# Causal mask inside the score matmuls instead of selects on the probabilities

### What is the reference?

```python
scores = jnp.einsum('bhqd,bhkd->bhqk', q, k) * scale
causal = jnp.tril(jnp.ones((S, S), dtype=bool))
scores = jnp.where(causal, scores, jnp.finfo(scores.dtype).min)
attn = jax.nn.softmax(scores, axis=-1)
out = jnp.einsum('bhqk,bhkd->bhqd', attn, v)
...
x = x + attention(xn) + ffn(xn)      # xn = layernorm(x)
```

### What does the change do?

Each score slot now begins with four matmuls (two row groups by two halves of the partitions) that write the mask to the diagonal blocks of the tile, with the constants of the maxima pass in exchanged places: the identity as weights and the triangle as moving data. The score matmuls then add to it. GpSimd's selects and their semaphore are gone, and the value products wait for the exponential directly.

```diff
@@ kernel @@
-    GROUP_SLOT = {1: (0, 0), 3: (0, 1), 5: (0, 2), 7: (0, 3), 8: (0, 4),
-                  10: (1, 0), 12: (1, 1), 14: (1, 2), 16: (1, 3), 17: (1, 4)}
...
@@ gpsimd @@
-            def mask_group(b, half, group):
...
-                pool.wait_ge(exp_done, exps)
-                for r in range(2):
...
-                    for view in diagonals(group, r):
-                        pool.affine_select(out=view, in_=view, compare_op=ALU.is_ge, fill=0.0, base=0,
-                                           pattern=[[0, view.shape[1]], [1, KB]], channel_multiplier=-1)\
-                            .then_inc(masked, 1)
...
-                    if k in GROUP_SLOT and has(0):
-                        mask_group(b, *GROUP_SLOT[k])
@@ tensor, scores @@
-                for pp, j, col in pieces(chunk):
+                here = pieces(chunk)
+
+                diag = [col // KB for _, _, col in here]
+                n = len(diag)
+                step = diag[-1] if n == 2 else 1
+                for g in range(2):
+                    ps = scores_buf(k)[:, BANK * g:BANK * g + BANK].rearrange("p (a n) -> p a n", n=KB)
+                    rows_g = slice(ROW_GROUP * g, ROW_GROUP * g + KB)
+                    for r in range(2):
+                        nc.tensor.matmul(ps[64 * r:64 * r + 64, 0:diag[-1] + 1:step, :], mask[rows_g, 1, 0:KB],
+                                         mask[rows_g, 0, 0:n * KB].rearrange("k (a n) -> k a n", n=KB),
+                                         start=True, stop=False, skip_group_check=True)
+                for i, (pp, j, col) in enumerate(here):
...
-                                q_stack[par][heads, c + KB * j:c + S], start=True, stop=True)
+                                q_stack[par][heads, c + KB * j:c + S],
+                                start=False, stop=i == n - 1, skip_group_check=True)
@@ tensor, pv @@
-                pe.wait_ge(masked, at(N_MASK, b, off, masked_after(half, i) - 1))
+                pe.wait_ge(exp_done, at(SLOTS, b, off, 9 * half + min(2 * i + 1, 8)))
```

More of the change, by code:

```diff
@@ L250, in layernorm_attention_moe_kernel @@
         exp_done = sem("exp_done")
-        masked = sem("masked")
         v_ps_done = sem("v_ps_done")
@@ L447, in fill_pads @@
                 pool.wait_ge(pad_ready, 8)
[L449 to L456, removed]
-            def mask_group(b, half, group):
[L460 to L465, removed]
-                pool.wait_ge(exp_done, exps)
-                for r in range(2):
-                    if r == 1:
-                        pool.wait_ge(const_loaded, CONSTS)
-                        pool.wait_ge(masked, even)
-                    for view in diagonals(group, r):
-                        pool.affine_select(out=view, in_=view, compare_op=ALU.is_ge, fill=0.0, base=0,
-                                           pattern=[[0, view.shape[1]], [1, KB]], channel_multiplier=-1)\
-                            .then_inc(masked, 1)
-                pool.wait_ge(const_loaded, CONSTS)
-                pool.wait_ge(masked, both)
             def rotate(b, qk):
```

### Where does the old version spend its time?

One profiled execution on the slowest core, in us unless ns is written; L12 is line 12 of the kernel. 1 busy time (PEld: TensorE's weight loads), 2 busy tenths in 40 slices (PEclk: granted clock), 3 DMA queues, 4 the chain that ended last, 5 costly groups with the idle time before them and its releaser, 6 DMA issues. The chain is left out here.

```text
span 706.6 us, 23338 instructions
## 1 busy us (share of the span) xinstructions
PE 592.0 (84%) x9056; PEld 330.8 (47%) x9056; DVE 557.6 (79%) x1089; ACT 419.5 (59%) x546; POOL 401.3 (57%) x682
## 2 busy tenths in 40 slices
PE   1277898989898998989998998989999998989861
PEld 1144454545445454544545454544545454545421
DVE  4569888888897888879888888889898887685711
ACT  1222666656575666647576666667576665666760
POOL 5432647567574656647574756657484755643460
PEclk9669899999999999999999999999999999999995
DMA  2443424353533345353344535353443535241221
GB/s 73 119 113 91 107 83 140 107 159 98 150 115 115 107 124 156 96 146 104 114 116 124 149 112 154 105 155 105 120 129 112 141 115 151 83 127 59 67 80 63
DMA packets 90886, 80.95 MB, mean 115 GB/s; under 512 B 26510, under 2 KB 74126, under 8 KB 90766
## 3 DMA queue, kind: packets, MB, share of 16 engines
q1 hardware_dynamic: 90778, 79.47, 38.7%
HBM read 52.96 MB, written 25.69 MB: 111 GB/s over the span
## 5 line engine op out<-in xcount | busy, mean ns | idle before, releaser
L853 DVE TENSOR_REDUCE block_max<-ring_ps 128x16 f32<-128x1024 f32 x288 | 346.4, 1216 | 54.2 <-PE ring_ps L681 53.8
L550 ACT ACTIVATE probs<-ring_ps 128x1024 f32<-128x1024 f32 x288 | 291.5, 1025 | 151.0 <-PE ring_ps L644 150.5
L473 POOL TENSOR_SCALAR_AFFINE_SELECT probs<-probs 64x256 f32<-64x256 f32 x512 | 205.5, 418 | 149.0 <-ACT probs L550 125.2
L698 PE MATMUL pv_ps<-probs,v_pad 128*32 128x512 f32 (+7 forms) x2048 | 159.1, 418 | 3.8 <-POOL probs L473 2.0
L644 PE MATMUL ring_ps<-q_stack,k_stack 51*64 51x512 bf16 (+7 forms) x2048 | 118.8, 297 | 2.7 <-DVE block_max L853 0.4
L681 PE MATMUL ring_ps<-k_stack,q_stack 48*64 48x512 bf16 (+7 forms) x2048 | 116.0, 286 | 0.0
L672 PE MATMUL ring_ps<-mask 64*64 64x128 bf16 (+1 forms) x1152 | 67.0, 219 | 22.8 <-ACT probs L550 19.9
L698 PEld LDWEIGHTS pv_ps<-probs,v_pad 128*32 128x32 f32 x2048 | 50.7, 109 | 75.5 <-issue 62.5
L644 PEld LDWEIGHTS ring_ps<-q_stack,k_stack 51*64 51x64 bf16 x2048 | 40.7, 105 | 71.1 <-issue 59.0
L481 POOL TENSOR_TENSOR rope_a<-rope_a,rope_b 128x512 f32<-128x512 f32 x31 | 39.7, 1280 | 56.6 <-DVE rope_b L892 56.6
L776 PE MATMUL misc_ps<-w_sb,hT 128*128 128x128 f32 x512 | 69.9, 285 | 1.0 <-ACT hT L563 1.0
(11 more groups left out here) (72 smaller groups left out, 669.4 us busy)
## 6 DMA issues: line engine op xcount, KB each, us to landing
w_sb<-in_L_ffn_W_dram SPq DMA_DIRECT2D x32, 256.0 KB, 2.9
pv_dram<-pv_sb SPq DMA_DIRECT2D x32, 256.0 KB, 2.3
q_parts_dram<-parts SPq DMA_DIRECT2D x32, 192.0 KB, 3.2
k_parts_dram<-parts SPq DMA_DIRECT2D x32, 192.0 KB, 3.2
k_stack<-k_parts_dram SPq DMA_DIRECT2D x64, 96.0 KB
q_stack<-q_parts_dram SPq DMA_DIRECT2D x64, 96.0 KB
x_in<-in_L_attn_x_dram SPq DMA_DIRECT2D x16, 256.0 KB, 4.6
k_stack<-k_parts_dram SPq DMA_DIRECT2D x64, 64.0 KB
```

Source lines behind the costliest of these rows:

```text
L473: pool.affine_select(out=view, in_=view, compare_op=ALU.is_ge, fill=0.0, base=0, pattern=[[0, view.shape[1]], [1, KB]], channel_multiplier ...
L550: nc.scalar.activation(probs[:, k % 9, :], scores_buf(k)[:, :], ACT.Exp, scale=SCALE)\
L698: last = nc.tensor.matmul(pv_ps[32 * p:32 * p + 32, KB * j:S], v_pad[par][:, j, PH * half + p, :], probs[:, ch, col:col + S - KB * j], sta ...
L853: nc.vector.tensor_reduce(block_max[:, k // 9, k % 9, :], max_buf(k)[:, :].rearrange("q (a c) -> q a c", c=KB), AX.X, ALU.max).then_inc(bl ...
```

### How fast was the old version?

| what | before |
|---|---|
| median of 3 runs | 708.05 us (705.93 to 712.05) |
| the profiled execution, its own time | 708.33 us |
| its span in the profile | 706.6 us |
| TensorE busy | 592.0 us (84%), 9056 matmuls |
| VectorE busy | 557.6 us (79%) |
| ScalarE busy | 419.5 us (59%) |
| GpSimd busy | 401.3 us (57%) |
| selects, L473 | 512 of 418 ns mean, 205.5 us |
| score matmuls, L644 | 2048 of 297 ns mean, 118.8 us |
| mask matmuls of the maxima, L672 | 1152 of 219 ns mean, 67.0 us |
| TensorE idle before the value products, L698, ended by GpSimd's selects | 2.0 us |
| mean granted TensorE clock | 0.959 |

### Faster or slower?

Change in run time: +2.0%.

The changed kernel takes 721.77 us (median of 4 runs, 719.13 to 725.7), against 708.5 us (4 runs) for the kernel before: the ratio is 1.020, with a 95% interval of 1.015 to 1.025. It is 13.3 us slower. The profiled execution took 720.68 us, its span is 718.9 us, and the mean granted clock is 0.959, as before.

What follows compares the result with a forecast made beforehand. The prediction took TensorE to bound the kernel where the change acts. It summed 708 us + 11.5 us for mask matmuls - 10 us coming back to about 709.5 us, with 699 to 720 us as range.

Steps and rivals of the forecast that it cites:

- What bounds the kernel is TensorE, and nearly all of the selects' time lies beside the path: TensorE is busy 84% of the span and waits only 2.0 us for GpSimd's 205.5 us of selects.
- 12 of 18 slots pay 0.06 us each, 11.5 us: Mask matmuls on TensorE delay about 12 of a row's 18 score slots by 0.06 us, over 16 rows: 11.5 us added.
- 10 us come back, 8 of them from the cast that no longer waits behind GpSimd's addition: GpSimd's residual addition ends before VectorE's cast begins, returning 8 us at the first FFN product; 2.0 us more before value products.
- The 10.9 us that I took for TensorE's wait: TensorE's first FFN product was said to wait 10.9 us in all for VectorE's small cast; 8 us counted as returning.
- the 2.0 us before the value products: TensorE's wait for GpSimd's selects before the value products, 2.0 us, was counted as coming back in full.
- the way to a slower end: All 18 slots pay in full, GpSimd's addition collides with another small VectorE instruction, nothing returns: 724 us; slower by over 1%: 0.28.
- TensorE's wait for the numerator (30.7 us): Where TensorE waits for the normalised numerator, about 1.9 us a row, the added mask columns were said to fall into the wait.

### Why was the prediction wrong?

**The main cause.** The changed kernel is 13.3 us slower (721.77 against 708.5 us), and some two thirds of that come from an order of two instructions that the diff does not touch. VectorE's normalisation of the attention's numerator (`numer`) and GpSimd's split of the next input into two parts (`xnT_lo`) run at the same time in 12 of the 16 rows (sequences), each reading two tensors in SBUF, and the one that gets going first holds the other up. Before, the normalisation came first in 9 of these 12 rows; after, in none, and in a row where the order changed TensorE's output product waits 0.93 us longer (1.88 us instead of 0.95 us). With GpSimd made to start the split only after the normalisation, the changed kernel takes 707.56 us, and the kernel before 703.85 us. The order alone is thus worth 14 us after the change and 5 us before it; the difference, 9 us, is this cause's share, and the 3.7 us between these two kernels are what the mask matmuls cost. With neither selects nor mask matmuls the kernel still took 720.43 us, and with both 722.98 us: each half of the change turns the order around by itself. The granted clock does not make the difference: in the profiled executions TensorE's clock fell behind a stall in three rows of either kernel, and its mean is 0.959 in both.

The Trainium skill, "SBUF — State Buffer", section "SBUF: two separate sides", has the rule behind it: VectorE and GpSimd share a pair of ports, and an exclusive lock goes to whichever starts first, for its whole instruction, also where VectorE reads two tensors in SBUF. The traces agree in the durations: the normalisation takes 0.66 us where it goes first and mostly 1.58 to 1.62 us in the changed kernel, where it goes second, and the split beside it 1.87 us or 1.26 to 1.30 us. On who starts first the profile's start times agree only from 0.09 us on: in eight rows of the kernel before, the split's record starts 0.07 us earlier and the normalisation still goes first.

**"What bounds the kernel is TensorE, and nearly all of the selects' time lies beside the path": right.** TensorE waited only 2.0 us for the selects before its value products. But the conclusion, that their removal could only give a little, was wrong. Work off the path also fixes when the engine's next instruction starts. With the selects gone, the split starts 0.08 us after the end of ScalarE's copy (`xnT_hi`), which it waits for, instead of 0.17 us; GpSimd is idle before it in both kernels (1.82 and 9.43 us), and why it starts sooner stays open.

**"12 of 18 slots pay 0.06 us each, 11.5 us": right in kind, too large.** A slot is one of the 18 steps of a row, and eight of them pay, 0.02 to 0.06 us each. With the split made to wait for the normalisation in both kernels, a row takes 39.43 us without the mask matmuls and 39.82 us with them: 0.39 us a row, about 6 us, or 3.7 us by the two medians. Where a slot pays in full, the four added matmuls move its score matmuls by 0.08 us, and 0.02 to 0.03 us of it comes back before the maxima pass. Slots 6 and 8 of a row of the kernel after (start us, us, work):

```profile
370.99 0.25 PE L605 MATMUL ring_ps<-mask 64*64 64x128 bf16 x4
371.07 0.39 PE L613 MATMUL ring_ps<-q_stack,k_stack 51*64 51x320 bf16 x8
371.29 0.23 PE L642 MATMUL ring_ps<-mask 64*64 64x128 bf16 x4
...
373.57 0.25 PE L605 MATMUL ring_ps<-mask 64*64 64x128 bf16 x4
...
375.32 0.25 PE L605 MATMUL ring_ps<-mask 64*64 64x128 bf16 x4
375.40 0.39 PE L613 MATMUL ring_ps<-q_stack,k_stack 51*64 51x256 bf16 x8
375.95 0.25 PE L642 MATMUL ring_ps<-mask 64*64 64x128 bf16 x4 [0.16 <-ACT probs L507]
```

In slot 6 the maxima's masks (L642) come 0.30 us after the slot's start, where the kernel before has 0.25 us, and the slot takes 2.58 us (370.99 to 373.57) instead of 2.52 us. In slot 8 they wait for an exponential and come 0.63 us after the start. The kernel before has the same 0.63 us for this slot, here from 329.67 to 330.30; the addition vanished in the wait:

```profile
329.67 0.41 PE L644 MATMUL ring_ps<-q_stack,k_stack 51*64 51x256 bf16 x8
330.30 0.25 PE L672 MATMUL ring_ps<-mask 64*64 64x128 bf16 x4 [0.22 <-ACT probs L550]
```

**"10 us come back, 8 of them from the cast that no longer waits behind GpSimd's addition": this step failed.** The first half happened as I described it: without the selects GpSimd's residual addition ends before VectorE's small cast starts, and the cast takes 0.19 us instead of 1.30 us. But TensorE did not get its product sooner by it. The 10.9 us that I took for TensorE's wait stand in a row of its weight loads, and here the weight load idles while the matmuls before it still stream. The kernel before, TensorE around a cast of 1.30 us:

```profile
323.51 1.06 PE L698 MATMUL pv_ps<-probs,v_pad 128*32 128x512 f32 x8
...
324.50 0.19 PEld L716 LDWEIGHTS misc_ps<-xnT_hi,w_hi 128*128 128x128 f32 x1 [0.84 <-DVE m_parts L881]
324.50 0.51 PE L716 MATMUL misc_ps<-xnT_hi,w_hi 128*128 128x512 f32 x1
```

The kernel after, with a cast of 0.19 us:

```profile
327.85 0.19 DVE L851 CAST m_parts<-m_rest 64x64 bf16<-64x64 f32 x1
...
328.34 1.07 PE L668 MATMUL pv_ps<-probs,v_pad 128*32 128x512 f32 x8
...
329.33 0.19 PEld L686 LDWEIGHTS misc_ps<-xnT_hi,w_hi 128*128 128x128 f32 x1 [0.84 <-issue]
329.33 0.50 PE L686 MATMUL misc_ps<-xnT_hi,w_hi 128*128 128x512 f32 x1
```

In both the product starts 0.99 us after the value products, and its weight load has idled 0.84 us; only the name of the releaser changed. The matmul's own row shows no idle time. The slot takes 3.20 us in both kernels. The other gains are as small: slot 8 is 0.21 us shorter without the selects and slot 9 as much longer, and the 2.0 us before the value products all stood in the last rows, behind 673 us, where the last stretch, from the last row's first score matmul to the end, went from 42.45 to 41.52 us.

**The term that was missing.** The sum was 708 + 11.5 - 10 = 709.5 us. What the runs showed is 708.5 us, plus about 4 us (by the medians) for the mask matmuls, plus 9 us for the order of the normalisation and the split, and almost nothing back. The order stood in the sum at nothing. As the way to a slower end I named a collision between GpSimd and a small VectorE instruction, with all 18 slots paying 17 us and nothing coming back, at 724 us (the terms make 725). The kind was right, but the pair and the price were others: not the residual addition with a small instruction, but the split with the normalisation, and the masks cost 4 to 6 us instead of 17. That 724 us lies close to the measured time is luck. I had looked at TensorE's wait for the numerator (30.7 us) only as a place where added columns vanish, at 1.9 us a row; but 12.9 us of it are one wait at the end of the kernel, and a row whose normalisation goes first waits 0.95 us. The trace of the kernel before already held both orders, with 832 ns as the mean of an instruction whose shortest was 659 ns, and that should have been asked first.

### What carries over to other kernels?

When the mean of an instruction stands well above its shortest duration, look for what runs beside it, and ask which order of the two the change will give; if one of them is on the path, fix the order with a wait, which here was worth 5 us even to the kernel before. Lightening an engine moves the start of all that it still does. An idle time ahead of a weight load need not be idle time of TensorE, here 10.9 us of it were worth nothing: count a wait only if the matmul's row has it too.

### What did the runs show of the hardware?

**Less than 0.02 us decides.** In the kernel before, VectorE's normalisation (L933) came through in 0.66 us where its record starts 0.07 us behind that of GpSimd's split (L528). In one row it starts 0.09 us behind, and has to wait:

```profile
305.25 1.26 POOL L528 TENSOR_TENSOR xnT_lo<-xnT,xnT_hi 128x512 fp32r<-128x512 f32 x1 [1.82 <-ACT xnT_hi L615]
305.34 1.72 DVE L933 TENSOR_TENSOR numer<-numer,denom 128x512 f32<-128x512 f32 x1
...
307.21 1.46 PE L795 MATMUL misc_ps<-w_out_sb,numer 128*128 128x128 f32 x8 [2.03 <-DVE numer L933]
```

At 71 to 73 ns it was first in all eight rows. At 89 ns and above it was first in no row of any of the four kernels that leave the order open (before, changed, with neither selects nor mask matmuls, with both). The instruction whose record starts first is thus not always the one that goes first.

**A stall of 1.9 us can cost the clock as well.** After the collision above TensorE ran at half its clock, 1.2 instead of 2.4 GHz. Two equal stretches of the kernel before, behind a row with the collision and one without it (busy us of each engine and instructions, then the granted clock, the DMA share and GB/s):

```profile
307.80:311.20 3.40, 3.40 (x39) 1.81 (x40) 2.31 (x3) 1.02 (x1) 1.39 (x4) 0.51 0.55 155
348.80:352.20 3.40, 3.40 (x56) 1.91 (x54) 2.57 (x4) 1.02 (x1) 2.72 (x7) 1.00 0.61 178
```

The three rows of the kernel before in which the split went first had a stall of 2.03 us and all three a fall of the clock behind it; they took 42.03 to 42.07 us, 2.6 us more than the others, of which the longer stall makes 1.1 us. After the change 3 of 12 rows with a stall of 1.88 to 1.91 us had one, and took 42.27 to 42.31 us, 1.5 us more than the others. The kernel with neither selects nor mask matmuls had four falls and the one with both had three, behind stalls of 1.94 to 1.98 us. In the 12 rows no fall came behind a stall of 0.95 us in any kernel, nor behind the four of 1.16 to 1.48 us and the one of 1.83 us in the two kernels in which the split waits for the normalisation. What decides between the 3 and the other 9 rows was not tried.
